# Encoder norms on ScalarE and the queries' root in the exponent: one change to a two-layer kernel on one core

### What is the reference?

```python
# encoder, four times; both norms of each layer are what the change moves
h = (x - mu) * rsqrt(var + 1e-5) * ln1_s + ln1_b
q, k, v = h @ Wq + bq, h @ Wk + bk, h @ Wv + bv
x = x + linear_attention(elu(q) + 1, elu(k) + 1, v) @ Wo + bo
h = (x - mu) * rsqrt(var + 1e-5) * ln2_s + ln2_b
x = x + relu(h @ W1 + b1) @ W2 + b2
# windowed attention, twice; q's norm and the scores are what the change touches
q, k = l2norm(q) * qs, l2norm(k) * ksc
q, k = rotary_xpos(q, k)
sim = einsum(q * 8, k)            # a query sees its window of 64 and the one before
o = softmax(where(mask, -max, sim)) @ v
x = x + o @ wo                    # then shift, norm, gated gelu, w2
# at the end
out = x0 + layernorm(encoder) * silu(windowed)
```

### What was edited?

- The four applications of each encoder norm go from VectorE to ScalarE, as `x * rstd + shift`. The shift, `-mean * rstd`, is formed by two new instructions on GpSimd, on 128x4 elements, ahead of the addition of the bias row.
- The queries are rotated but no longer multiplied by their root. The exponent takes that root as its scale, row by row: `exp(rnorm * (sim - max))`. The maximum and the subtraction act on the scores without it. Only the keys are multiplied by their root, and queries and keys have semaphores of their own, so the queries' transposes no longer wait for the root.
- The scores of a sequence's first tile are made as those of the second already were, by blocks of 64 queries.
- The strings that hold the order of all engines' pieces are new, in both layers. ScalarE has two pieces more in each encoder step, VectorE two less.

The diff, with the strings of the order left out:

```diff
--- before.py
+++ after.py
@@ -1077,7 +1077,7 @@
         n = lambda name, *shape: sb(f"e{i}_{name}", *shape)
         return dict(
             xb=n("xb", P, NQ, D), stats=n("stats", P, NQ, 6), mom=n("mom", P, NQ, 2),
-            var=n("var", P, NQ), rstd=n("rstd", P, NQ), n=n("n", P, NQ, D), h=n("h", P, W),
+            var=n("var", P, NQ), rstd=n("rstd", P, NQ), shift=n("shift", P, NQ), n=n("n", P, NQ, D), h=n("h", P, W),
             q_exp=n("q_exp", P, W), q_pos=n("q_pos", P, W), kv1=n("kv1", P, NQ, 2 * D + 1),
             kv_mat=n("kv_mat", P, 2, D + LH), rec=n("rec", P, NQ, LH), attn=n("attn", P, W), at=n("at", P, W))
 
@@ -1141,8 +1141,8 @@
           Banks(ctx, nc, "enc1", psum[4:6], e_all, before=[(R, 1), (M, 0)])]
     Ff = Banks(ctx, nc, "mix", psum[6:8], mix_jobs, before=[(M, 1), (M, 2)])
 
-    e_names = ["var", "rstd", "normed", "q_ready", "k_exp", "k_ready", "xb", "step"]
-    l_names = ["squared", "norm2", "rnorm", "scaled", "turned", "rotated", "exp", "reciprocal", "weights", "v_mid0", "v_mid1", "step"]
+    e_names = ["var", "minus", "shift", "rstd", "normed", "q_ready", "k_exp", "k_ready", "xb", "step"]
+    l_names = ["squared", "norm2", "rnorm", "scaled", "turned", "q_rotated", "k_rotated", "exp", "reciprocal", "weights", "v_mid0", "v_mid1", "step"]
     f_names = ["shifted", "h_half", "var", "rstd", "normed", "gelu", "xb", "step"]
     p_names = ["var", "rstd", "x_loc", "x_enc", "step"]
     z_names = ["var", "rstd", "normed", "half", "scaled", "tanh", "done", "step"] + [f"{n}{p}" for n in ("again", "stored") for p in range(NP)]
@@ -1343,8 +1343,8 @@
                                                start=True, stop=True), job)
                         yield
                 for t in range(NT):
-                    pe.wait_ge(SL["rotated"], NT * n + t + 1)
                     for a, name in enumerate(("qt", "kt")):
+                        pe.wait_ge(SL[f"{name[0]}_rotated"], NT * n + t + 1)
                         job = (n, f"{name}{t}")
                         Lo.wait_free(pe, job)
                         for j in range(NB):
@@ -1362,14 +1362,13 @@
                     for job in jobs:
                         Lo.wait_free(pe, job)
                     for j in range(NB):
-                        for i in range(2 if t else 1):
+                        for i in range(2):
+
+                            keys, at = slice(WIN * (i + 1) if t else 0, WIN * (i + 1) + P if t else P), slice(j * P, (j + 1) * P)
                             for a, job in enumerate(jobs):
-                                rows, at = slice(FDH * a, FDH * (a + 1)), slice(j * P, (j + 1) * P)
-                                if t == 0:
-                                    pe.matmul(Lo.tile(job)[:, at], q_t[rows, j, 0:P], k_t[rows, j, 0:P], start=(j == 0), stop=False)
-                                else:
-                                    pe.matmul(Lo.tile(job)[WIN * i:WIN * (i + 1), at], q_t[rows, j, P + WIN * i:P + WIN * (i + 1)],
-                                              k_t[rows, j, WIN * (i + 1):WIN * (i + 1) + P], start=(j == 0), stop=False)
+                                rows = slice(FDH * a, FDH * (a + 1))
+                                pe.matmul(Lo.tile(job)[WIN * i:WIN * (i + 1), at], q_t[rows, j, t * P + WIN * i:t * P + WIN * (i + 1)],
+                                          k_t[rows, j, keys], start=(j == 0), stop=False)
                     for job in jobs:
                         Lo.is_filled(pe.matmul(Lo.tile(job)[:], ident_b[:], mask, start=False, stop=True), job)
                     yield
@@ -1456,10 +1455,20 @@
     def on_scalar(act):
         def enc(i):
             e, bank, S = EB[i], En[i], SE[i]
+
+            def normalise(n, k):
+                act.wait_ge(S["shift"], 2 * n + k + 1)
+                x = pair(x_enc, LSTEP * (n % 2) + i)
+                for t in range(NQ):
+                    last = act.activation(e["n"][:, t, :], x[:, t, :], ACT.Identity, scale=e["rstd"][:, t:t + 1], bias=e["shift"][:, t:t + 1])
+                last.then_inc(S["normed"], 1)
+
             for n in range(LF * NP):
                 lf, depth = n // NP, n // 2 % LSTEP
                 col = e_col[lf][:, depth]
                 bq, ln_s, ln_b, b1 = col[:, 0:1], col[:, 1:3], col[:, 3:5], col[:, 5:5 + NB]
+                normalise(n, 0)
+                yield
                 if n % NP == 0:
                     act.wait_ge(enc_loaded, N_ENC * (lf + 1))
                     act.wait_ge(biases, lf + 1)
@@ -1481,6 +1490,8 @@
                 job = (n, "at")
                 bank.wait_filled(act, job)
                 bank.is_emptied(act.activation(e["at"][:], bank.tile(job)[:], ACT.Copy), job)
+                yield
+                normalise(n, 1)
                 yield
                 job = (n, "h2")
                 bank.wait_filled(act, job)
@@ -1527,7 +1538,7 @@
                     for a in range(2):
                         Lo.wait_emptied(act, (n, f"s{t}{a}"))
                     for h in range(FH):
-                        last = act.activation(sim[:, t, h, :], sim[:, t, h, :], ACT.Exp, accum_out=sim_sum[:, t, h:h + 1])
+                        last = act.activation(sim[:, t, h, :], sim[:, t, h, :], ACT.Exp, scale=rnorm[:, t, h:h + 1], accum_out=sim_sum[:, t, h:h + 1])
                     last.then_inc(SL["exp"], 1)
                     yield
 
@@ -1620,7 +1631,11 @@
                     pool.wait_ge(enc_loaded, N_ENC * (lf + 1))
                 for k in range(2):
                     pool.wait_ge(S["var"], 2 * n + k + 1)
+                    pool.tensor_scalar(e["shift"][:], e["mom"][:, :, 0], -1.0, None, ALU.mult).then_inc(S["minus"], 1)
                     pool.tensor_tensor(e["rstd"][:], e["var"][:], half_pow[:, 0:NQ], ALU.pow).then_inc(S["rstd"], 1)
+                    pool.wait_ge(S["minus"], 2 * n + k + 1)
+                    pool.wait_ge(S["rstd"], 2 * n + k + 1)
+                    pool.tensor_tensor(e["shift"][:], e["shift"][:], e["rstd"][:], ALU.mult).then_inc(S["shift"], 1)
                     pool.tensor_tensor(e["xb"][:], pair(x_enc, p), e_row[lf][:, depth, 2 + k, :].unsqueeze(1).to_broadcast([P, NQ, D]), ALU.add).then_inc(S["xb"], 1)
                     yield
 
@@ -1719,9 +1734,6 @@
                     dve.wait_ge(SP["x_enc"], p + 1)
                 moments_of(dve, step, x, e["stats"], e["mom"], e["var"], S["var"])
                 yield
-                dve.wait_ge(S["rstd"], 2 * n + 1)
-                normalise(dve, x, e["mom"], e["rstd"], e["n"]).then_inc(S["normed"], 1)
-                yield
                 if n % NP == 0:
                     dve.wait_ge(biases, lf + 1)
                 if n == 0:
@@ -1765,9 +1777,6 @@
                 bank.wait_emptied(dve, job)
                 moments_of(dve, step, x, e["stats"], e["mom"], e["var"], S["var"])
                 yield
-                dve.wait_ge(S["rstd"], 2 * n + 2)
-                normalise(dve, x, e["mom"], e["rstd"], e["n"]).then_inc(S["normed"], 1)
-                yield
                 job = (n, "out2")
                 bank.wait_filled(dve, job)
                 dve.wait_ge(S["xb"], 2 * n + 2)
@@ -1790,9 +1799,11 @@
             def rotate(n, t):
                 dve.wait_ge(SL["scaled"], NT * n + t + 1)
                 dve.wait_ge(SL["turned"], NT * n + t + 1)
-                step(dve.tensor_tensor(sq[:, t], sq[:, t], turned[:, t], ALU.add))
+                q, k = slice(0, FH), slice(FH, 2 * FH)
+                dve.tensor_tensor(qk[:, t, q], sq[:, t, q], turned[:, t, q], ALU.add).then_inc(SL["q_rotated"], 1)
+                step(dve.tensor_tensor(sq[:, t, k], sq[:, t, k], turned[:, t, k], ALU.add))
                 dve.wait_ge(SL["rnorm"], NT * n + t + 1)
-                dve.tensor_tensor(qk[:, t], sq[:, t], rnorm[:, t, :].unsqueeze(2).to_broadcast([P, 2 * FH, FDH]), ALU.mult).then_inc(SL["rotated"], 1)
+                dve.tensor_tensor(qk[:, t, k], sq[:, t, k], rnorm[:, t, k].unsqueeze(2).to_broadcast([P, FH, FDH]), ALU.mult).then_inc(SL["k_rotated"], 1)
 
             for n in range(LF * B):
                 if n % B == 0:
@@ -1884,43 +1895,44 @@
 TURNS = {
     "sync": (
-        "ggrgrgrgrgrgrgwsrsrwrwxsxsxsxsxsxsxsxsxsxsxsxsxsxszzzzxxzzzz"),
+        "ggrgrgrgrgrgrgwsrsrwrwxsxsxsxsxsxsxsxsxsxsxsxsxsxszzzxzxzzzz"),
     "tensor": (
...
```

More of the change, by code:

```diff
@@ L1886 @@
     "sync": (
-        "ggrgrgrgrgrgrgwsrsrwrwxsxsxsxsxsxsxsxsxsxsxsxsxsxszzzzxxzzzz"),
+        "ggrgrgrgrgrgrgwsrsrwrwxsxsxsxsxsxsxsxsxsxsxsxsxsxszzzxzxzzzz"),
     "tensor": (
         "ggggggggggmmgmgggmmggmmggmmggmmggggggggmmmmgggrgggrmmggrmmmrgggmmgmgrmmgmmgmgmmgmgmmmrggmmmgmgggggggggmmmmgggr"
-        "gggrggmmmrmrgggmmgmrmgmmgmmgmgmmgmgmmmmgrgmmgmgmmgggggmgggmmmmmggggggrggmmmmrrgggmmgmrgmmmgmmgmgmmmgrgmmmgmgmm"
-        "mmgrgmmgggmgmgmmgggmmmmmggggggrggmmmmrgggmmgmrgmmgmmgmgmmmmgrgmmmmggmmgmgmmmgggmgmgmmgggmmmrmmgggrgggrggmmmmrr"
@@ L1892 @@
[L1892 to L1896, removed]
@@ L1897 @@
```

(40 more changed lines are left out.)

### What did one profiled run look like?

How to read it: one execution, slowest core, us unless ns; L and a number is a source line. 1 busy time by engine, 2 the same in 40 slices (tenths; PEclk the granted TensorE clock), 3 DMA queues, 4 the chain that set the end, 5 groups by cost and what they waited for, 6 DMA issues and landing times.

```text
span 1204.1 us, 26796 instructions
## 1 busy us (share of the span) xinstructions
PE 1059.1 (88%) x10016; PEld 777.0 (65%) x10032; DVE 958.6 (80%) x2142; ACT 692.9 (58%) x1724; POOL 583.8 (48%) x542
## 2 busy tenths in 40 slices
PE   4987998989999999698899899889988989997987
PEld 3665776767776777466656666466665655764664
DVE  2767778888878887889987977698796888779885
ACT  4362647474747464465666566556766657556453
POOL 3033232333233332747855667367665568275542
PEclk8998999999999999889989999899999999999999
DMA  5021000010001000100500000000000000000001
GB/s 180 2 65 53 12 2 23 2 24 2 15 2 24 2 15 2 36 15 18 176 6 8 13 12 10 3 12 12 10 12 3 13 12 10 3 11 12 19 22 36
DMA packets 25566, 27.25 MB, mean 23 GB/s; under 512 B 8496, under 2 KB 20288, under 8 KB 25440
## 3 DMA queue, kind: packets, MB, share of 16 engines
q1 hardware_dynamic: 25008, 24.77, 7.3%
q10 hardware_dynamic: 432, 0.79, 0.2%
HBM read 16.11 MB, written 2.10 MB: 15 GB/s over the span
## 4 chain that ended last, share of the span: by engine, by line
PE 49%; DVE 26%; ACT 10%; issue 8%; POOL 3%; another core or an unknown queue 1%; DMA 1%; POOLq 0%; SPq 0%; DVEq 0%; ACTq 0%
PE bank L615 4%; PE bank L1342 4%; PE bank L1314 4%; PE bank L606 4%; PE bank L607 3%; PE bank L1306 3%; PE bank L479 3%; ACT sim L1530 3%; PE bank L565 2%; PE bank L1449 2%; DVE l_sq L1787 2%; DVE norm L1783 1%; DVE l_sq L1793 1%; PE bank L459 1%
## 5 line engine op out<-in xcount | busy, mean ns | idle before, releaser
L832 POOL TENSOR_TENSOR y<-y,part 128x256 f32<-128x256 f32 x128 | 97.5, 762 | 231.2 <-ACT part L746 229.2
L746 ACT ACTIVATE part<-bank,mix 128x128 f32<-128x128 f32 x272 | 85.2, 370 | 89.5 <-PE bank L615 80.9
L1640 POOL TENSOR_TENSOR l_turned<-l_qk,l_rot 128x256 f32<-128x256 f32 x128 | 117.0, 945 | 14.1 <-ACT l_qk L1508 14.1
L1648 POOL TENSOR_TENSOR sim<-sim,sim_rec 128x1024 f32<-128x1024 f32 x32 | 60.6, 1897 | 99.6 <-DVE sim_rec L1824 99.6
L1644 POOL TENSOR_TENSOR rnorm<-norm,half_pow 128x16 f32<-128x16 f32 x32 | 105.9, 3308 | 2.6 <-DVE norm L1784 1.2
L1342 PE MATMUL bank<-l_w,l_h 128*128 128x512 f32 x192 | 93.0, 612 | 5.4 <-ACT l_h L1502 4.2
L615 PE MATMUL bank<-w_down_t,hid 128*128 128x128 f32 x544 | 89.8, 290 | 6.4 <-DVE hid L1013 5.5
L615 PEld LDWEIGHTS bank<-w_down_t,hid 128*128 128x128 f32 x544 | 76.7, 195 | 25.5 <-issue 15.7
L737 ACT ACTIVATE tanh_g<-bank 128x256 f32<-128x256 f32 x136 | 53.0, 389 | 65.4 <-PE bank L607 55.3
L1530 ACT ACTIVATE sim<-sim 128x128 f32<-128x128 f32 x256 | 75.2, 296 | 22.0 <-DVE sim L1818 21.9
L606 PE MATMUL bank<-xn_t,w_in_t 128*128 128x256 f32 x272 | 86.8, 401 | 0.2 <-issue 0.2
(11 more groups left out here) (262 smaller groups left out, 2943.2 us busy)
## 6 DMA issues: line engine op xcount, KB each, us to landing
l_v<-l_v SPq DMA_DIRECT2D x32, 128.0 KB, 2.3
e_w<-L_attn_w SPq DMA_DIRECT2D x4, 768.0 KB, 7.2
w_in_t<-L_ffn_w_in SPq DMA_DIRECT2D x4, 512.0 KB, 5.9
kv_chunks<-kv SPq DMA_DIRECT2D x128, 16.0 KB
l_wm<-L_ffn_w SPq DMA_DIRECT2D x2, 789.0 KB, 8.3
l_w<-L_ffn_w SPq DMA_DIRECT2D x2, 768.0 KB, 9.5
w_down_t<-L_ffn_w_down SPq DMA_DIRECT2D x4, 256.0 KB, 6.4
e_row<-L_attn_row SPq DMA_DIRECT2D x2, 512.0 KB, 5.6
```

The source lines that it names most:

```text
L746: last = act.activation(part[:, n % 2, t, :], M.tile(job)[:, t * D:(t + 1) * D], ACT.Copy, scale=mix[:, p, t, e:e + 1])
L832: ins = pool.tensor_tensor(y[:, p], y[:, p], part[:, n % 2], ALU.add)
L1640: last = pool.tensor_tensor(turned[:, t, hs, to], qk[:, t, hs, src], by, ALU.mult)
L1648: pool.tensor_tensor(sim[:, t], sim[:, t], sim_rec[:, t].unsqueeze(2).to_broadcast([P, FH, P]), ALU.mult).then_inc(SL["weights"], 1)
```

### What were the times without the change?

| | before |
|---|---|
| median of 3 runs (lowest to highest) | 1205.76 us (1201.08 to 1208.8) |
| the profiled execution's own time | 1206.74 us |
| its span in the profile | 1204.1 us |
| TensorE matmuls busy | 1059.1 us, 88% |
| VectorE busy | 958.6 us, 80% |
| ScalarE busy | 692.9 us, 58% |
| GpSimd busy | 583.8 us, 48% |
| share of the chain of waits that ended last | TensorE 49%, VectorE 26%, ScalarE 10%, issue 8%, GpSimd 3% |
| granted TensorE clock, mean | 0.968 of full speed |

### What happened to the run time?

The edit cost 0.82% of the run time.

The changed kernel takes 1215.53 us at the median of 20 runs (1211.99 to 1222.49), against 1206.83 us of the kernel before (20 runs, 1201.08 to 1213.56). The ratio is 1.0082, with a 95% interval of 1.0066 to 1.0098: slower by 0.8%.

The account below looks back on a forecast made before the run. The prediction took TensorE to bound the kernel, idle some 11 us in each 100 of layer 1. About 16 us of waits plus 4 us of smaller gaps would go: 1206 less 20 is 1186 us, range 1164 to 1204.

Parts of the forecast that it names:

- the forecast had looked for 20: Layer 1: about 16 us of TensorE's waits go, plus 4 us of smaller gaps as VectorE releases PSUM banks sooner.
- TensorE bounds the kernel, and its work stays: Layer 1: TensorE busy 89 us in 100, nearly all its work stays; only part of about 70 us idle is winnable.
- VectorE loses some 80 us: Layer 1's 640 us: norms, 60.6 us, and half the root's multiplication, about 19 us, leave VectorE; load 81% to about 69%.
- ScalarE takes over 128 applications at the 296 ns of an exponent, 38 us, and stays well under TensorE: Layer 1: the norms' applications add 38 us to ScalarE, raising its load from 63% to about 69%, well under TensorE.
- What counts is TensorE's waits for VectorE, of which 16 us go: Layer 1: waits for rotated queries and keys, state matrix and norms, 9.7, 7.4 and 5.6 us; about 16 of 23 go.
- The strongest way to the other side: Encoder norms crossing three engines: 32 norms each delay TensorE 0.5 us more, relief hidden, about 1222 us; slower by over 1%: 0.07.

### Why was the prediction wrong?

The forecast was 1186 us, faster by over 1%; the kernel became slower by 0.8%, 1215.5 against 1206.8 us. The main cause is the price of operands that differ by row (here a scale, or a scale and a shift, read for each of the 128 rows) on ScalarE. An exponent of 128x128 takes 389 ns with a scale by row and 296 without, and a norm's application with scale and shift by row 485 ns, where 302 are taken with fixed numbers. With these operands left out, and their numbers with them, and all else kept, the changed kernel took 1190.7 us, 1.2% faster than before; with the exponents' scale alone left out 1200.4 us. The same scale put alone into the kernel before made that one slower by 18 us. The trace of the kernel before had this price, in ScalarE's evictions of 128x512, which took 597 ns plain, 687 with a bias by row, 776 with scale and bias by row:

```profile
L1468 ACT ACTIVATE e_h<-bank,e_col 128x512 f32<-128x512 f32 x15 | 11.5, 776 | 18.3 <-PE bank L1243 18.2
L1492 ACT ACTIVATE e_q_pos<-bank,e_col 128x512 f32<-128x512 f32 x16 | 11.0, 687 | 6.3 <-PE bank L1306 6.1
L1483 ACT ACTIVATE e_at<-bank 128x512 f32<-128x512 f32 x16 | 9.5, 597 | 7.7 <-PE bank L1243 7.5
```

That 1190.7 us lies close to the forecast is luck. Of the 14 us by which that run's span is shorter than before, 11 lie ahead of the last matmul of layer 0's experts, a part that the new order shortens, and only 3 in layer 1, where the forecast had looked for 20. So two steps failed: what the change costs on ScalarE, and what it gives back to TensorE.

- *TensorE bounds the kernel, and its work stays.* Right but for 5 us: 1059.1 and 1063.6 us of matmuls. The new blocks of 64 queries did not change it: the scores took 18.9 + 16.6 us of matmuls from 560 us on before, and 34.7 after. The transposes of queries and keys took 36.1 us instead of 29.9, and 35.8 without the operands by row, so these operands are not the reason; it stays open.
- *VectorE loses some 80 us.* Too much: 64 us. The norms went, but halving the queries' share did not halve the time. The two wide instructions took 1.41 and 1.38 us, the three halves that replace them 0.87, 0.84 and 0.92 on the mean, so 0.16 us were saved for each of 32 tiles instead of the 0.6 us that went into the sum. The relief from the queries' root is worth something still: with that root put back on VectorE, and off the exponents, the changed kernel took 1221.1 us, no less than with it on ScalarE, and the queries' transposes then waited 26.9 us for it.
- *ScalarE takes over 128 applications at the 296 ns of an exponent, 38 us, and stays well under TensorE.* This is the step that failed first. The row that was taken as a measure has no operand by row. The applications took 52.6 us, and the exponents, for which nothing was added, 23.6 us more (75.2 to 98.8). ScalarE's busy time rose by 70 us. Its share of the time after layer 0's experts went from 60 to 69%; the forecast of "about 69%" came true by luck, from a start read too high (63%) and a rise taken too small. It did stay well under TensorE, and cost time all the same. At the 90 ns that an operand by row adds in the evictions before, 256 exponents with one and 128 applications with two give 46 us; the run without them gave back 25 us of time.
- *What counts is TensorE's waits for VectorE, of which 16 us go.* This step failed too. After layer 0's experts the idle time of TensorE that VectorE ended was 33.8 us before and 31.8 after, and 33.5 in the run without the operands by row. The state matrix's wait (7.4 us before) went, the norms' wait only changed its engine (5.6 us for VectorE before, 5.0 for ScalarE after), and waits of queries and keys rose from 9.7 to 14.2 us. Idle time that ScalarE ended, which the sum did not hold, rose from 35.4 to 50.5 us; 10.5 us of the rise lie ahead of two kinds of eviction that the change did not touch (8.1 us before, 18.6 after), which in 13 of the 14 waits after had stood behind exponents in ScalarE's order.
- *The strongest way to the other side: the norm's longer way over three engines.* It named the right side and the wrong cause. Instead of 0.5 us longer, a norm's way became shorter: from the variance to the last application it took 5.2 us at the median before and 4.0 after, as the ends of these instructions in both traces give it. GpSimd's two additions took 324 and 236 ns each, and GpSimd was not busier than before.
- *The order.* The prediction gave it nothing. The part up to the end of layer 0's experts became 8 us shorter (563.4 to 555.5 us), and with the old computation in the new order it was shorter too (551.6 us). So the loss in layer 1 was 20 us, of which 8 were hidden.

What stays open: whether the change would pay in an order made with the true prices. The changed computation in the old order took 1249.9 us and the old computation in the new order 1260.2 us, which says only that these two orders cannot be swapped.

### What carries over to other kernels?

Price an instruction that moves to another engine by a row with the same kinds of operands, not only the same size: here a scale or bias by row on ScalarE cost some 90 ns at 128 columns as at 512, a third of a plain instruction on 128. When a change relieves one engine and loads another, look at who ends the waits of the engine that bounds the kernel on both sides: here it waited as long for ScalarE as for VectorE before the change (35.4 and 33.8 us), so work moved from one to the other had little to win. An engine at 58% of the span is not free if its order is fixed: 24 us more on it, put into the kernel before, came out as 18 us at the end.

### What did the runs show of the hardware that was not expected?

- An exponent with a sum by row is followed by a read of the accumulator of 188 ns, and from one exponent's start to the next it took 292 ns with a fixed scale and 385 with a scale by row: all of the 93 ns reach the engine's time. Four applications of a norm started every 385 ns with two operands by row and every 200 ns without.
- The same VectorE addition of two inputs of 128x512 took from 675 to 1223 ns in the changed kernel. Of the 64 additions in the rotation, 20 took 1204 to 1223 ns, and each of these ran at the same time as a GpSimd multiplication of 128x256 for the same rotation; the other 44 took 675 to 782 ns, and none of them did. That the two hold each other up would fit this, and would be part of why halving the queries' share did not halve its time; no run took GpSimd's multiplications away, so it is not shown.
